# An attention block on one core: the MLP's normalisations move to ScalarE, three expansions move into the loop's last slots, and the contraction is taken in two rounds

**Trace summary.** How to read it: one execution, slowest core, us unless ns; L and a number is a source line. 1 busy time by engine, 2 the same in 40 slices (tenths; PEclk the granted TensorE clock), 3 DMA queues, 4 the chain that set the end, 5 groups by cost and what they waited for, 6 DMA issues and landing times.

```text
span 277.2 us, 8446 instructions
## 1 busy us (share of the span) xinstructions
PE 228.4 (82%) x3241; PEld 155.2 (56%) x3241; DVE 192.9 (70%) x862; ACT 171.0 (62%) x292; POOL 155.2 (56%) x203
## 2 busy tenths in 40 slices
PE   5996877898799869979987985997697675999874
PEld 5754334564476446647644753675475553668634
DVE  7758894769758364975745699677989999357230
ACT  5376358988666968776685865568445783441540
POOL 8052306778778586487868547577453684300350
PEclk9997799999989999988999998699879997999999
DMA  5646633340551062044015204300000500010111
GB/s 151 162 108 178 166 107 88 100 135 1 138 137 42 15 171 61 4 112 124 3 33 153 61 4 118 103 17 8 0 5 4 154 2 2 0 38 2 39 38 40
DMA packets 26258, 19.56 MB, mean 71 GB/s; under 512 B 4453, under 2 KB 26090, under 8 KB 26218
## 3 DMA queue, kind: packets, MB, share of 16 engines
q1 hardware_dynamic: 24770, 18.88, 24.8%
q10 hardware_dynamic: 1448, 0.14, 0.4%
HBM read 3.42 MB, written 1.05 MB: 16 GB/s over the span
## 4 chain that ended last, share of the span: by engine, by line
PE 50%; DVE 27%; ACT 14%; issue 7%; DMA 1%; ACTq 1%; DVEq 0%
DVE masked_s L1409 9%; PE sc L623 5%; PE acc L643 5%; PE acc L486 5%; ACT pe_ring L1075 5%; PE sc L465 3%; PE sc L446 3%; PE misc L359 3%; PE acc L501 3%; PE sc L428 3%; DVE stack L1521 2%; PE misc L522 2%; PE misc L385 2%; PE acc L513 2%; PE misc L544 2%
## 5 line engine op out<-in xcount | busy, mean ns | idle before, releaser
L1409 DVE CUSTOM_DVE_ANT_0 masked_s<-sc,mask_band 128x192 bf16<-128x192 f32 x192 | 56.9, 352 | 25.5 <-PE sc L428 24.8
L1075 ACT ACTIVATE pe_ring<-sc 128x1024 f32<-128x1024 f32 x56 | 57.6, 1028 | 18.8 <-PE sc L446 18.4
L927 POOL TENSOR_SCALAR_AFFINE_SELECT pe_ring<-pe_ring 128x512 f32<-128x512 f32 x48 | 31.3, 653 | 38.1 <-ACT pe_ring L1075 37.8
L935 POOL TENSOR_SCALAR_AFFINE_SELECT pl_ring<-pl_ring 128x1024 f32<-128x1024 f32 x32 | 35.2, 1099 | 12.7 <-ACT pl_ring L1082 12.5
L1082 ACT ACTIVATE pl_ring<-sc 128x1024 f32<-128x1024 f32 x32 | 32.8, 1024 | 14.4 <-PE sc L465 14.3
L486 PE MATMUL acc<-pe_ring,v 128*32 128x128 f32 x896 | 38.4, 292 | 0.0
L929 POOL TENSOR_SCALAR_AFFINE_SELECT pe_ring<-pe_ring 128x512 f32<-128x512 f32 x48 | 31.0, 646 | 0.0
L486 PEld LDWEIGHTS acc<-pe_ring,v 128*32 128x32 f32 x896 | 22.2, 113 | 7.7 <-issue 1.0
L446 PE MATMUL sc<-stack 64*128 64x128 bf16 x448 | 23.4, 227 | 3.2 <-DVE maxc L1409 3.0
L446 PEld LDWEIGHTS sc<-stack 64*128 64x128 bf16 x448 | 13.5, 97 | 17.7 <-issue 15.9
L428 PE MATMUL sc<-stack 64*64 64x192 bf16 x384 | 18.1, 266 | 4.4 <-DVE maxc L1409 2.8
(11 more groups left out here) (190 smaller groups left out, 475.7 us busy)
## 6 DMA issues: line engine op xcount, KB each, us to landing
stack<-parts SPq DMA_DIRECT2D x96, 128.0 KB, 2.5
stack<-zeros SPq DMA_DIRECT2D x11, 128.0 KB, 2.8
rest<-L_attn_x SPq DMA_DIRECT2D x4, 256.0 KB, 3.5
out<-phi_q SPq DMA_DIRECT2D x4, 256.0 KB, 2.3
xn_all<-L_attn_x SPq DMA_DIRECT2D x3, 256.0 KB, 5.1
w<-L_attn_W SPq DMA_DIRECT2D x2, 256.0 KB, 3.1
xn_all<-L_attn_x SPq DMA_DIRECT2D x4, 64.0 KB, 1.9
stack<-c_cols SPq DMA_DIRECT2D x16, 16.0 KB
```

The costliest lines, as they stand in the source:

```text
L927: pool.affine_select(out=prev, in_=prev, pattern=[[0, 4], [-1, C]], compare_op=ALU.is_gt, fill=0.0, base=0, channel_multiplier=1)
L935: pool.affine_select(out=p, in_=p, pattern=[[0, 8], [1, C]], compare_op=ALU.is_ge, fill=0.0, base=0, channel_multiplier=-1).then_inc(lin_m ...
L1075: nc.scalar.activation(dst, src, ACT.Exp).then_inc(sc_free(use), 1)
L1409: ins = nc.vector.tensor_tensor_reduce(out=masked_s[:, g % 2, o:o + w], in0=sc_of(use)[:, o:o + w], in1=mask, scale=1.0, scalar=2 * NEG, o ...
```

**Old kernel.**

- time, median of 3 runs: 278.37 us (276.41 to 280.02)
- the profiled execution: its own time: 279.05 us
- the profiled execution: span of the trace: 277.2 us
- mean granted TensorE clock: 0.944
- PE busy: 228.4 us (82% of the span)
- VectorE (DVE) busy: 192.9 us (70%)
- ScalarE (ACT) busy: 171.0 us (62%)
- GpSimd (POOL) busy: 155.2 us (56%)
- chain that ended last, by engine: PE 50%, DVE 27%, ACT 14%, issue 7%

**Reference program.**

```python
xn = layernorm(x)
# _L0_attn_ref(xn, ...):
xn1 = ln(xn, g1, b1)
attn_out = swa(xn1, Wqkv_a, ...)        # 16 heads, causal band of 128 keys, softmax, then @ Wp
ssm_out  = linattn(xn1, Wqkv_s, ...)    # elu + 1.0001 feature maps, chunks of 128, divided by den + 1e-6, then @ Wo_s
mixed = (attn_out + ssm_out) @ Wo + bo
x1 = xn + mixed
h = ln(x1, gm, bm)
block = x1 + gelu(h @ W1 + b1m) @ W2 + b2m     # 128 -> 512 -> 128
# _L0_ffn_ref(xn, weight, bias):
q(t) = (t * 448 / max|t|) as float8_e4m3, back to float32, / (448 / max|t|)
ffn = q(xn) @ q(weight).T + bias
return x + block + ffn
```

**Change tried.** The statistics of the MLP's normalisation for batches 0 and 1 are taken in earlier slots. The normalisation itself of batches 0 to 2 is done by ScalarE (`norm_hidden`, four activations with a scale and a bias), with the shift worked out on VectorE; batch 3 keeps `norm_tokens`. `expand` works by halves, and the six halves of batches 0 to 2 stand at slots 45, 48, 49, 52, 55 and 56. For batches 0 and 1 ScalarE first lays a half into SBUF with its bias (`before_gelu`) and takes the Gelu there, in place, behind the loop; a third hidden buffer in `v[0]` is added. `contract` works in two rounds of two chunks. The quantisations and their turns stand in other places, and the order behind the loop is another.

```diff
--- before.py
+++ after.py
@@ -75,10 +75,12 @@
     KEEP_AT = {-7: 2, -6: 2, -5: 3, -4: 3, -2: 3, -1: 3, 0: 2, 1: 2}
 
     AMAX_AT = (B - 2) * NT + 6
-    QUANT_W_AT = NTILE - 5
-    QUANT_AT = [NTILE - 3, NTILE, NTILE + 1]
-    STATS_AT = [(B - 1) * NT + 1, (B - 1) * NT + 3, (B - 2) * NT + MIX_AT + 2]
-    NORM_AT = [NTILE - 8, NTILE - 7, NTILE - 2]
+    QUANT_W_AT = NTILE - 6
+    QUANT_AT = [NTILE - 4, NTILE - 3, NTILE - 1, NTILE]
+    STATS_AT = [NT + 12, 2 * NT + 12, (B - 2) * NT + MIX_AT + 1]
+    NORM_AT = [(B - 1) * NT, (B - 1) * NT + 2, NTILE - 4]
+    EXPAND_AT = {NTILE - 11: (0, 0), NTILE - 8: (0, 1), NTILE - 7: (1, 0), NTILE - 4: (1, 1),
+                 NTILE - 1: (2, 0), NTILE: (2, 1)}
     RE = 4
     RL = 3
 
@@ -180,6 +182,7 @@
 
         hid = [stacks[i][0][:, :, :].rearrange("p h t -> p (h t)").bitcast(F32).rearrange("p (k t) -> p k t", k=FC)
                for i in (KS, QS)]
+        hid.append(v[0][:, :, :, :].rearrange("p n z f -> p (n z f)")[:, 0:FC * L].rearrange("p (k t) -> p k t", k=FC))
         tail_a = stacks[QA][0][:, :, :].rearrange("p h t -> p (h t)").bitcast(F32)
         tail_b = stacks[KA][0][:, :, :].rearrange("p h t -> p (h t)")
         hn = [tail_a[:, 512 * k:512 * k + 512].rearrange("p (n d) -> p n d", n=N) for k in range(2)]
@@ -248,7 +251,9 @@
         amax_ready = sem("amax_ready")
         wq_ready = sem("wq_ready")
         xq_ready = sem("xq_ready")
+        h_root = sem("h_root")
         h_ready = sem("h_ready")
+        hid_ready = sem("hid_ready")
         skip_ready = sem("skip_ready")
         x_reloaded = sem("x_reloaded")
         stored = [sem(f"stored{k}") for k in range(2)]
@@ -537,9 +542,10 @@
                     .then_inc(misc_full, 1)
 
             def mix(b):
-                wait_misc_drained(pe, ("oT", b * N + N - 1))
                 m = open_misc(("mix", b))
                 for n in range(N):
+                    if n >= N - 2:
+                        wait_misc_drained(pe, ("oT", b * N + n))
                     tokens = slice(n * C, (n + 1) * C)
                     nc.tensor.matmul(m[:, tokens], oT[:, 0, tokens], w_mix[:, 0, :], start=True, stop=False)
                     ins = nc.tensor.matmul(m[:, tokens], oT[:, 1, tokens], w_mix[:, 1, :], start=False, stop=True)
@@ -615,15 +621,14 @@
                     ins = nc.tensor.transpose(m[:, n * C:(n + 1) * C], hn[b % 2][:, n, :], ident[:, :])
                 ins.then_inc(misc_full, 1)
 
-            def expand(b):
+            def expand(b, half):
                 wait_misc_drained(pe, ("hT", b))
-                for k in range(FC):
-                    if k % 2 == 0:
-                        dst = open_sc(("w1", b, k // 2))
-                    ins = nc.tensor.matmul(dst[:, (k % 2) * 512:(k % 2) * 512 + 512], w1[:, k * P:(k + 1) * P],
-                                           hT[b % 2], start=True, stop=True)
-                    if k % 2:
-                        ins.then_inc(sc_full, 1)
+                dst = open_sc(("w1", b, half))
+                for j in range(2):
+                    k = 2 * half + j
+                    ins = nc.tensor.matmul(dst[:, j * 512:(j + 1) * 512], w1[:, k * P:(k + 1) * P], hT[b % 2],
+                                           start=True, stop=True)
+                ins.then_inc(sc_full, 1)
 
             def feed(b):
                 wait_misc_drained(pe, ("xqT", b))
@@ -634,15 +639,20 @@
                                            start=True, stop=True)
                 ins.then_inc(misc_full, 1)
 
-            def contract(b):
-                wait_sc_drained(pe, ("w1", b, 0))
-                wait_sc_drained(pe, ("w1", b, 1))
-                a = open_acc(("w2", b))
+            def contract(b, half):
+
+                if b < 2:
+                    pe.wait_ge(hid_ready, FC * b + 2 * half + 2)
+                else:
+                    wait_sc_drained(pe, ("w1", b, half))
+                a = acc_of(("w2", b)) if half else open_acc(("w2", b))
                 for n in range(N):
-                    for k in range(FC):
-                        ins = nc.tensor.matmul(a[:, n * C:(n + 1) * C], hid[b % 2][:, k, n * C:(n + 1) * C],
-                                               w2[:, k, :], start=(k == 0), stop=(k == FC - 1))
-                ins.then_inc(acc_full, 1)
+                    for k in (2 * half, 2 * half + 1):
+                        ins = nc.tensor.matmul(a[:, n * C:(n + 1) * C], hid[b % 3][:, k, n * C:(n + 1) * C],
+                                               w2[:, k, :], start=(k == 0 and n == 0), stop=(k == FC - 1),
+                                               skip_group_check=True)
+                if half:
+                    ins.then_inc(acc_full, 1)
 
             def keep_going(n):
 
@@ -738,32 +748,34 @@
                     turn_quantised_weight()
                 if s == QUANT_AT[0] + 2:
                     turn_quantised(0)
-                for b in range(B - 2):
+                for b in range(B - 1):
                     if s == NORM_AT[b] + 1:
                         turn_hidden_in(b)
-                if s == NTILE:
+                if s in EXPAND_AT:
                     pe.wait_ge(w1_ready, 1)
-                    expand(0)
+                    expand(*EXPAND_AT[s])
 
             feed(0)
-            contract(0)
+            contract(0, 0)
+            contract(0, 1)
             to_tokens(B * N - 1)
-            turn_hidden_in(2)
-            expand(1)
+            turn_quantised(1)
+            contract(1, 0)
             to_columns(B * N - 1)
-            turn_quantised(1)
+            contract(1, 1)
             mix(B - 1)
-            contract(1)
+            turn_quantised(2)
+            contract(2, 0)
+            contract(2, 1)
+            turn_quantised(3)
+            turn_hidden_in(3)
             feed(1)
-            expand(2)
-            turn_quantised(2)
-            turn_quantised(3)
-            contract(2)
-            turn_hidden_in(3)
             feed(2)
+            expand(3, 0)
+            expand(3, 1)
             feed(3)
-            expand(3)
-            contract(3)
+            contract(3, 0)
+            contract(3, 1)
 
         @block.sync
         def _(sp):
@@ -1190,16 +1202,40 @@
                 wait_misc_full(act, use)
                 nc.scalar.activation(hT[b % 2], misc_of(use)[:, :], ACT.Copy).then_inc(misc_free(use), 1)
 
+            def before_gelu(b, half):
+
+                use = ("w1", b, half)
+                wait_sc_full(act, use)
+                for j in range(2):
+                    k = 2 * half + j
+                    ins = nc.scalar.activation(hid[b][:, k, :], sc_of(use)[:, j * 512:(j + 1) * 512],
+                                               ACT.Identity, bias=b1c[:, k:k + 1])
+                ins.then_inc(sc_free(use), 1)
+
             def gelus(b, ks=range(FC)):
-                if b >= 2:
-                    act.wait_ge(acc_full, b - 1)
                 for k in ks:
                     use = ("w1", b, k // 2)
+                    if b < 2:
+                        wait_sc_drained(act, use)
+                        nc.scalar.activation(hid[b][:, k, :], hid[b][:, k, :], ACT.Gelu).then_inc(hid_ready, 1)
+                        continue
+                    if b == 3:
+                        act.wait_ge(acc_full, 1)
                     wait_sc_full(act, use)
-                    ins = nc.scalar.activation(hid[b % 2][:, k, :], sc_of(use)[:, (k % 2) * 512:(k % 2) * 512 + 512],
+                    ins = nc.scalar.activation(hid[b % 3][:, k, :], sc_of(use)[:, (k % 2) * 512:(k % 2) * 512 + 512],
                                                ACT.Gelu, bias=b1c[:, k:k + 1])
                     if k % 2:
                         ins.then_inc(sc_free(use), 1)
+
+            def norm_hidden(b):
+                act.wait_ge(h_root, b + 1)
+                if b >= 2:
+                    wait_misc_full(act, ("hT", b - 2))
+                for n in range(N):
+                    t = b * N + n
+                    ins = nc.scalar.activation(hn[b % 2][:, n, :], x1_all[:, b, n, :], ACT.Identity,
+                                               bias=shift[:, 0, t:t + 1], scale=rs[:, 0, t:t + 1])
+                ins.then_inc(h_ready, 1)
 
             def norm(dst, b, k):
                 act.wait_ge(root_ready, 2 if b else 1)
@@ -1225,6 +1261,8 @@
                     prepare(b, s - (b - 1) * NT)
                 if 0 <= s < NTILE:
                     exp_tile(s)
+                if s - 1 in EXPAND_AT and EXPAND_AT[s - 1][0] < 2:
+                    before_gelu(*EXPAND_AT[s - 1])
                 for b in range(B):
                     for m in range(N):
                         if s == b * NT + CT_AT[m] + 1:
@@ -1247,18 +1285,18 @@
                         .then_inc(misc_free("wqT"), 1)
                 if s == QUANT_AT[0] + 3:
                     quantised_turned(0)
-                for b in range(B - 2):
+                for b in range(B - 1):
```

(27 more changed lines are left out.)

**Effect.** Change in run time: +1.0%.

The change makes the kernel slightly slower: 280.01 us median (277.59 to 281.54, 20 runs) against 278.44 us before (276.41 to 281.84, 20 runs). The ratio is 1.010, with a 95% interval of 1.0073 to 1.0126. The profiled execution took 278.84 us, its span is 277.1 us and its mean granted clock 0.938.

A forecast was written before the change was run, and what follows sets the result against it. The prediction took TensorE to bound the part behind the loop and VectorE the loop's last slots. It summed -11.6 + 4.9 + 1 - 2 = -7.7 us, about 270.7 us, and predicted 271.0 us, range 265 to 278.

The forecast's parts named there:

- about 4.9 us of it does not fit where it is put: In the loop's last slots, 11.5 us of new ScalarE work meets 6.6 us of room; overlapping overflows counted once, +4.9 us.
- The way to the other side: Halves and copies served strictly in turn through two score buffers, nothing hides, time 280 us; slower by over 2%: chance 0.10.
- ScalarE's 11.5 us: Work added to ScalarE in the loop's last slots: twelve normalisations, 6.0 us, and eight copies of 512 columns, about 5.5 us.
- 11.6 us of expansions off the part behind the loop: Three TensorE expansions of 4.66, 3.44 and 3.49 us leave the part behind the loop, or its last slot: -11.6 us.
- a wait of a microsecond or two: Behind the loop, the last batch's normalisation may become a wait, with batches 0 to 2 contracted early; size as named.
- 1 us for the statistics and other moves: Two statistics moved to mid-loop and the third quantisation copy before the loop's end cost perhaps 1 us more.
- 2 us back for a lighter VectorE: VectorE, bounding the loop's last slots, loses twelve normalisations, 5.8 us; being lighter gives back some 2 us.

**Why the prediction was wrong.**

The forecast was 271.0 us (265 to 278), faster; measured were 280.01 us, 1.0% slower.

**The main cause.** The half expansions in the loop's last slots cost more there than they save behind the loop. With the rest of the change kept and the expansions taken out of the slots again (which also puts the last mix back ahead of batch 1's contraction), the kernel took 272.8 us against 276.6 us before (ratio 0.989); with the halves in the slots the ratio is 1.010. In the profiled executions the ten slots from the exponential of tile 45 to that of tile 55 take 40.6 us with the halves and 29.3 us without, 11.2 us more, and the part after tile 55 takes 37.0 instead of 42.1 us, 5.1 us less. About half of the 11.2 us is one matter of order: ScalarE takes the copy of a half from PSUM to SBUF behind the exponential of the next tile, and that exponential waits for TensorE, which is at the expansion. Turning these two round, with nothing else changed, brought tiles 45 to 55 down to 34.5 us and the kernel to 272.9 us against 276.6 us before, a ratio of 0.988. The other 5.2 us (34.5 against 29.3 us) are the halves themselves: TensorE is busy 6.5 us more than without them and idle only 1.3 us less, so that most of the expansion did not fall into idle time even then.

**The step that failed: "about 4.9 us of it does not fit where it is put".** The prediction took the idle time of TensorE (6.9 us of 20) and of ScalarE (6.6 us of 20) in the kernel before, subtracted it from the new work, and counted the overflow once. Measured were 11.2 us, for the halves and their copies alone. The 20 us, from 210 to 230 us, were not the whole stretch either: from tile 45 to tile 55 before, ScalarE was idle for 12.4 us and TensorE for 6.8 us of 32.4 us, and what the halves put there was 5.0 us of copies and 7.8 us of matmuls, so that pooling over the right stretch would have given about 1 us and missed by more. Idle time can be pooled like this only for work that may start when the gap opens. Here the engines take their instructions in order and hand one another two buffers, and with the late copy a half is expansion, scores, exponential, copy, one behind the other. TensorE had 8.4 us idle between tiles 45 and 55 even with the halves in. A ScalarE that is strictly first in, first out is also what the Trainium skill states ("PSUM — Partial Sum Buffer", section "Engine vs sequencer instructions"); by that rule a copy queued behind an exponential can't pass it, and the trace agrees: one half was ready at 218.56 us, and its copy ran from 219.98 us, right behind the exponential that took 1.02 us from 218.94 us.

**The way to the other side had the number, in part by luck.** As the strongest case against its forecast the prediction named 280 us, because the halves and copies would be served in turn through the two score buffers so that nothing hides. The range ended at 278 us and left it out, which was too narrow. The 280 us are not the sum of its own terms, though: the 11.6 us of expansions saved and paid again, and on top most of ScalarE's 11.5 us, come to well over 280 us. The measured loss in the slots was 11.2 us in all, and the pair of buffers was at most a part of it: with the expansions in chunks through the other pair of PSUM buffers, still copied late, the kernel took 280.2 us against 276.6 us (1.014), and with the copy first in that kernel too 277.1 us against 278.3 us (0.994). The place of the copy in ScalarE's order counted in both. With the copy first, the two pairs differ by 1 us between tiles 45 and 55 (34.5 and 33.6 us).

**11.6 us of expansions off the part behind the loop.** This was too large, and one term was named but not priced. Moving the halves shortened the part after tile 55 by 5.1 us. Two of the six halves, 3.6 us, still stand after tile 55, and one of the three prices, 4.66 us, was read where the granted clock had fallen to 0.50 for a part of the expansion; the other two were 3.44 and 3.49 us. And with batch 1's contraction and batch 2's expansion no longer between the last mix and the last turn, TensorE waits 1.63 us for the last batch's normalisation ("a wait of a microsecond or two" in the prediction, left out of the sum), after which the last expansion ran at a lower granted clock and took 5.35 us and not 3.65 us. With the last mix placed ahead of one round of the contraction both went, 3.5 us in the trace, and the kernel took 276.8 us against 278.3 us (ratio 0.990, 0.980 to 1.000). The wait follows from the order, the clock not surely: two other kernels had the same wait and kept a granted clock of 1.00. The copy first and the mix sooner were not tried together; added up from their stretches (160.4 + 34.5 + 33.5 us, against 236.1 us before) they would save some 7 to 8 us, an estimate, and one that counts on the clock staying up.

**1 us for the statistics and other moves, 2 us back for a lighter VectorE.** Both were too small. The earlier statistics, put alone into the kernel before, lengthened tiles 0 to 45 by 4.8 us and shortened tiles 45 to 55 by 4.5 us, with the granted clock there at 1.00 and not 0.89 (ratio 1.007). All of the change but the halves cost 7.1 us up to tile 45, and gave 3.1 us between tiles 45 and 55 and 8.0 us after it, a gain of 4.0 us net where the prediction had a gain of 1 us. Most of the 8.0 us is a wait of TensorE for VectorE of 3.79 us shortly after tile 55, which is gone, and the lower clock behind it. That it is gone because the normalisations moved to ScalarE was argued, not tried alone.

**The clock.** Granted clock was 0.92 between tiles 45 and 55 in the change. An execution with the same slots (the kernel with the last mix placed sooner, behind the loop) at 1.00 took 39.3 us instead of 40.6 us. So of the 6.1 us that the copy's place made between tiles 45 and 55, about 4.8 us are the order's and 1.3 us may be the clock's; two executions of the same slots differed by as much as 1.5 us elsewhere. The lower clock itself stands behind a wait for a late copy: 2.27 us of idle TensorE, then a granted clock of 0.50 in each of the six microseconds from 207 us. The execution with the mix sooner has the same 2.27 us and no such fall, so that this wait alone does not settle it. At equal clock, with that execution beside the one with the copy first, TensorE's waits for the copies fell from 6.4 to 1.9 us. The mean over the whole execution is no guide: 0.944 before, 0.938 after.

The sum, from the profiled executions counted from tile 0: halves + 11.2 - 5.1, the rest of the change - 4.0, together about + 2 us (1.8 us between the sums as measured), beside 1.6 us between the medians.

**What to carry to other kernels.**

Idle time of an engine in a stretch is not room. Before moving work into gaps, write out who holds which buffer and in what order each engine takes its queue, and look at the longest path from one use of a buffer to the next: put a new piece's drain first in its engine's order, which was worth 6.1 of 11.2 us here; it did not make the piece free, and 5.2 us stayed. When work is moved forward out of the tail, ask what wait it was hiding there (here 1.63 us).

**What the runs showed of the hardware.**

TensorE's granted clock fell to half after some idle times and not after others of the same length. In the change TensorE was idle for 1.63 us, busy for 0.9 us and idle for 0.56 us, and during the last expansion, from 264.3 us on, it went from 2.4 to 1.2 GHz, with a granted clock of 0.50 in each of three microseconds (the third number from the end of a row):

```profile
265.00:266.00 1.00, 1.00 (x2) 0.39 (x2) 0.25 (x1) 0.00 (x0) 1.00 (x2) 0.50 0.00 0
266.00:267.00 1.00, 1.00 (x2) 0.33 (x1) 1.00 (x2) 0.00 (x0) 0.95 (x1) 0.50 0.00 0
267.00:268.00 1.00, 1.00 (x2) 0.33 (x1) 0.10 (x1) 0.42 (x1) 0.76 (x1) 0.50 0.53 172
```

The kernel with the copy first has the same waits and the same fall (0.76 between 255 and 262 us). The two kernels that expand through the other pair of buffers have the same waits too (1.64 and 1.63 us, then 0.56 us), and there the clock stayed at 1.00 and the expansion took 3.65 and not 5.35 us. The kernel with the mix sooner, without the long wait, kept 1.00 as well. It is the same with a wait of 2.27 us in the slots: in the change the clock was 0.50 in each of the six microseconds from 207 us, and in the kernel with the mix sooner it stayed at 1.00. First the change, then that kernel:

```profile
205.26 0.36 PE L433 MATMUL sc<-stack 64*64 64x192 bf16 x8 [2.27 <-ACT stack L1211]
```

```profile
209.09 0.36 PE L433 MATMUL sc<-stack 64*64 64x192 bf16 x8 [2.27 <-ACT stack L1211]
```

Longer idle times were followed by a fall in each of the three places looked at: 3.79 us in the kernel before, where the next expansion took 4.73 us, and 3.02 us in the two kernels with the other pair, where the next contraction took 5.46 and 5.47 us where the change takes 3.79 us. The Trainium skill ("TensorE: Matmul & The Clock Gate", section "What's actually happening") tells of a gate that sets the clock by how busy TensorE has been recently. The falls after idle times agree with its direction; why the same waits brought a fall in some kernels and none in others stays open.
